# Two of four high parts in each similarity layer made by GpSimd in place of ScalarE

## The chip, the cores and the metric

The kernel runs on the 8 cores of one Trainium2 chip, each with its own quarter of one of two images. The metric is the device time of the slowest core in microseconds (us). Engines: TensorE (PE; its weight loads are PEld), VectorE (DVE), ScalarE (ACT), GpSimd (POOL), and SyncE (SP), whose queue issues all DMAs.

## The reference, cut to what is computed

The input x is 2 images of 64x64 pixels with 64 channels. Four layers follow each other, each added to x after a group norm: a masked 3x3 convolution, two similarity layers, and a gated one-dimensional convolution. The change lies in the two similarity layers:

```python
def _L1_conv_ref(x, W):
    t = jnp.einsum('bhwc,cd->bhwd', x, W).reshape(B, hw, C)
    xf = x.reshape(B, hw, C)
    inv_norm = jax.lax.rsqrt(jnp.maximum(jnp.sum(xf * xf, axis=-1, keepdims=True), EPS))
    xn = xf * inv_norm
    sim = jnp.einsum('bic,bjc->bij', xn, xn)
    sim = jnp.power(jax.nn.relu(sim), GAMMA)      # GAMMA = 2
    y = jnp.einsum('bij,bjc->bic', sim, t)
    return y.reshape(B, H, Wd, C)
...
x = x + _L0_conv_ref(_gn(x), L0_conv_kernel, L0_conv_bias)
x = x + _L1_conv_ref(_gn(x), L1_conv_W)
x = x + _L2_conv_ref(_gn(x), L2_conv_W)
x = x + _L3_conv_ref(_gn(x), L3_conv_W_in, L3_conv_conv_w, L3_conv_conv_b, L3_conv_W_out)
```

So each layer makes unit vectors xn of 4096 pixels, the 4096x4096 products between them, squares the positive ones and uses them as weights for sums over t.

## The kernel before

**Tiles.** Every core computes both similarity layers for its whole image. The 4096 pixels stand as two halves of 2048 (partitions 0 to 63 and 64 to 127 of X and Xn), and a half as four chunks of 512. A unit vector is kept as two 16-bit parts: the high part is Xn rounded to 16 bits, the low part is what the rounding left. The high parts of the first half are written to partitions 0 to 63 of XS, the low parts to partitions 64 to 127; XR holds them the other way round, so that products of both kinds come out of two matmuls (L1060, L1068).

**The opening of a layer.** `unit_vectors(i)` on VectorE (L742) makes chunk i of Xn for both halves from a factor in PSUM and Hn in SBUF. `high_part(i)` on ScalarE (L550) makes the high part of the first half's chunk i, and `low_part(i)` on VectorE (L748) subtracts it from Xn; both of its inputs lie in SBUF. For chunk 0, further copies put both parts into XR at once (L552, L752); for the other chunks SP's queue does that by DMA (L427, L428). The second half's parts are both made by GpSimd (L489, L491), which first waits until VectorE has finished its two squares (`whole_ready`), and SP moves them (L447, L449).

**Blocks.** The products are cut into blocks of 512 by 512 pixels, `STEPS` of them in an order made up front (`BLOCKS`). Of each block TensorE makes the products (`similarities`, two pairs of PSUM banks in turn), ScalarE takes the positive part in two halves (`relu`, L562, into R), and ScalarE squares it (L572) into P; the first two blocks are squared by VectorE (`whole_square`, L781). TensorE then makes the weighted sums with P (L1099). As products are symmetric, a block off the diagonal is used twice: VectorE transposes its 32x32 squares (`turn_quads`, L768), SP's queue puts them in place by four DMAs (`place_quads`, L438), and TensorE makes the turned sums (L1119).

**What sets the order.** Each engine runs its instructions in the order written, and waits on semaphores. TensorE makes the products of three blocks ahead before the first weighted sums. The products of block n of the first column (n = 0 to 3) need the low part of chunk n, so the first four blocks follow the four low parts. ScalarE's order at the opening is high_part(0), a copy of values, high_part(1), first half of relu(0), high_part(2), second half of relu(0), high_part(3), then relu(1) and so on. VectorE's order is unit 0, low 0, unit 1, unit 2, low 1, unit 3, low 2, square of block 0, low 3, square of block 1, then transposes; in the first layer two instructions of `output_scales` (L671, two inputs from SBUF) stand behind the first transpose. In SP's queue the copies of the first half's chunks come first, then those of the second half's chunks, with the first two sets of `place_quads` among them, then all other sets.

Of the kernel before, what the change touches and what calls it, by code (L numbers as in the profile page):

```python
# [17 lines left out]
ALU = mybir.AluOpType  # L18
# [3 lines left out]
B, IMG, C = 2, 64, 64  # L22
# [10 lines left out]
BANK = 512  # L33
CHUNKS = HT // BANK
# [147 lines left out]
SQUARED_BY_ACT = (slice(0, BANK), slice(BANK, 2 * BANK), slice(2 * BANK, 2 * BANK + BANK // 2))  # L182
SQUARED_BY_DVE = (slice(3 * BANK, HT), slice(2 * BANK + BANK // 2, 3 * BANK))
SPREAD_BANK = 4
VALUES_BEHIND_SPREAD = 1

def spread_place(i, tile):

    return SPREAD_BANK + tile, slice(i * 128, (i + 1) * 128)  # L190

# [27 lines left out]
def chunk(n):  # L219
    return slice(n * BANK, (n + 1) * BANK)  # L220
# [42 lines left out]
def build(nc, x, x_strips, constants, placed_weights, w_in, dw_w, dw_b, w_out, out):  # L263
    with ExitStack() as ctx:
# [3 lines left out]
        def sem(name):  # L268
            return ctx.enter_context(nc.semaphore(name))

        X = sb("X", [HC, HT])
        Xn = sb("Xn", [HC, HT])
        Hn, Hsq = sb("Hn", [HC, HT]), sb("Hsq", [HC, HT])
        XS = sb("XS", [128, T], F16)
# [5 lines left out]
        ones = sb("ones", [128, 128])  # L280
# [78 lines left out]
        bc_ready, xn_ready = sem("bc_ready"), sem("xn_ready")  # L359
        hi_ready = [sem(f"hi{h}_ready") for h in range(HALVES)]  # L360
        lo_ready = [sem(f"lo{h}_ready") for h in range(HALVES)]
        first_hi_crossed, first_lo_crossed = sem("first_hi_crossed"), sem("first_lo_crossed")
        keys_moved = [sem(f"keys{i}_moved") for i in range(CHUNKS)]
        queries_moved = [None] + [sem(f"queries{i}_moved") for i in range(1, GROUPS)]
# [94 lines left out]
        @block.gpsimd  # L459
        def _(pool):  # L460
            nc.gpsimd.memset(ones[:], 1.0).then_inc(ones_ready, 1)  # L461
            nc.gpsimd.memset(row_of[:], 0.0).then_inc(row_of_zeroed, 1)
            pool.wait_ge(row_of_zeroed, 1)
            for a in range(HTILES // NORM_PACK):
                view = row_of[:, a * NORM_PACK:(a + 1) * NORM_PACK, :].rearrange("r k (h c) -> r k h c", h=HALVES)
                nc.gpsimd.affine_select(out=view, in_=view, compare_op=ALU.not_equal, fill=1.0, base=-a * HALVES,
                                        pattern=[[-32, NORM_PACK], [-1, HALVES], [0, C]],
                                        channel_multiplier=1).then_inc(rows_of_ready, 1)

            pool.wait_ge(consts_loaded, 16)
            pool.wait_ge(placed_loaded, 16)
            for side, ky in enumerate((0, 2)):
                for k in range(SEAMS):
                    nc.gpsimd.tensor_tensor(conv_seam[:, side, k, :], conv_w[:, ky, :],
                                            mask[:, k:k + 1].to_broadcast([128, C]), ALU.mult).then_inc(seam_w_ready, 1)

            nc.gpsimd.tensor_tensor(w_sq[:], w_diag, w_diag, ALU.mult).then_inc(wsq_ready, 1)

            rows = half_of(1)
            for layer in range(LAYERS):
                pool.wait_ge(whole_ready, (layer + 1) * SQUARES_BY_DVE)
                for i in range(CHUNKS):
                    cols, at = chunk(i), chunk(CHUNKS + i)
                    pool.wait_ge(xn_ready, layer * CHUNKS + i + 1)
                    one = ones[rows, 0:1].to_broadcast([C, BANK])
                    nc.gpsimd.tensor_tensor(XR[rows, at], Xn[rows, cols], one, ALU.mult).then_inc(hi_ready[1], 1)  # L489
                    pool.wait_ge(hi_ready[1], layer * CHUNKS + i + 1)  # L490
                    nc.gpsimd.tensor_tensor(XS[rows, at], Xn[rows, cols], XR[rows, at], ALU.subtract).then_inc(  # L491
                        lo_ready[1], 1)

        @block.scalar
        def _(act):
# [25 lines left out]
            for layer in range(LAYERS):  # L521
                if layer == 1:

                    act.wait_ge(wtapsT_ready, 1)
                    nc.scalar.activation(w_taps[:].rearrange("p s d -> p (s d)"), PS[:, 3, 0:2 * DI], ACT.Copy)
                    nc.scalar.activation(gate_t[:], PS[0:C, 3, 2 * DI:3 * DI], ACT.Copy)
                    for half in (half_of(0), half_of(1)):
                        nc.scalar.activation(gate_hi[half, :], PS[0:C, 3, 2 * DI:3 * DI], ACT.Copy)
                    nc.scalar.activation(w_outT[:], PS[:, 3, 3 * DI:3 * DI + C], ACT.Copy).then_inc(w_last_ready, 1)
                group_std(layer + 2)  # L530
                act.wait_ge(norm_ready, layer + 2)
                for cols in SQUARED_BY_ACT:
                    nc.scalar.activation(Hsq[:, cols], X[:, cols], ACT.Square, bias=nshift[:],
                                         scale=rstd[:]).then_inc(hsq_ready, 1)
                def copy_values(n):
                    v = VALUES_ORDER[n]
                    if n == 1:
                        act.wait_ge(n2max_ready, layer + 1)
                        nc.scalar.activation(nrm[:], n2[:], ACT.Abs_reciprocal_sqrt).then_inc(nrm_ready, 1)
                    act.wait_ge(t_ready, layer * VALUE_BATCHES + n + 1)  # L540
                    nc.scalar.activation(TW[:, :, v * VBATCH:(v + 1) * VBATCH, :], value_sums(v), ACT.Copy).then_inc(
                        tw_ready, 1)

                for n in range(VALUE_BATCHES - VALUES_BEHIND_SPREAD):
                    copy_values(n)

                def high_part(i):
                    act.wait_ge(xn_ready, layer * CHUNKS + i + 1)
                    cols = chunk(i)
                    nc.scalar.activation(XS[0:C, cols], Xn[0:C, cols], ACT.Copy).then_inc(hi_ready[0], 1)  # L550
                    if i == 0:
                        nc.scalar.activation(XR[C:HC, cols], Xn[0:C, cols], ACT.Copy).then_inc(first_hi_crossed, 1)  # L552

                def relu(step, parts=range(2)):
                    at = layer * STEPS + step
                    if at >= R_SLOTS:
                        wait_squared(act, *divmod(at - R_SLOTS, STEPS))
                    for e in parts:
                        bank = PAIRS[(at * 2 + e) % len(PAIRS)]
                        act.wait_ge(s_ready, at * 2 + e + 1)  # L560
                        cols = columns_of(step, e * HALF_TILES)
                        nc.scalar.activation(tiles_of(Rr[at % R_SLOTS], step, e),  # L562
                                             PS[:, bank:bank + 2, 0:cols].rearrange("p z (c n) -> p z c n", n=HALF_BANK),
                                             ACT.Relu, scale=RELU_SCALE).then_inc(relu_done, 1)

                def square(step):
                    at = layer * STEPS + step
                    act.wait_ge(relu_done, at * 2 + 2)
                    if at >= P_SLOTS:
                        wait_weights_used(act, *divmod(at - P_SLOTS, STEPS))  # L570
                    cols = made_cols(step)
                    nc.scalar.activation(Pp[at % P_SLOTS][:, cols], Rr[at % R_SLOTS][:, cols], ACT.Square).then_inc(sq_done, 1)  # L572

                high_part(0)
                for n in range(VALUE_BATCHES - VALUES_BEHIND_SPREAD, VALUE_BATCHES):
                    copy_values(n)
                high_part(1)
                relu(0, [0])
                high_part(2)
                relu(0, [1])  # L580
                high_part(3)
                for step in range(STEPS):
                    if step + 1 < STEPS:
                        relu(step + 1)
                    if not squared_by_dve(step):
                        square(step)
# [17 lines left out]
        def _(dve):  # L604
# [113 lines left out]
            for layer in range(LAYERS):  # L718
# [25 lines left out]
                def low_part(i):  # L744

                    rows, cols = half_of(0), chunk(i)
                    dve.wait_ge(hi_ready[0], layer * CHUNKS + i + 1)
                    nc.vector.tensor_tensor(XS[C:HC, cols], Xn[rows, cols], XS[rows, cols], ALU.subtract).then_inc(  # L748
                        lo_ready[0], 1)
                    if i == 0:  # L750
                        dve.wait_ge(lo_ready[0], layer * CHUNKS + 1)
                        nc.vector.tensor_copy(XR[rows, cols], XS[C:HC, cols]).then_inc(first_lo_crossed, 1)  # L752
# [149 lines left out]
        def _(pe):  # L902
# [74 lines left out]
            for layer in range(LAYERS):  # L977
# [47 lines left out]
                squared_norms(SQUARED_BY_DVE[1], stop=True).then_inc(n2_ready, 1)  # L1025
                for v in other_values[:-VALUES_BEHIND_SPREAD]:
                    wait_normed(v)
# [216 lines left out]
```

## Time and profile before

| what | us |
|---|---|
| median of the runs | 434.86 |
| fastest run | 434.34 |
| profiled execution, whole | 436.61 |
| profiled execution, span of the slowest core (core 4) | 434.8 |
| spans of the eight cores | 429.4 to 434.8 |

The span is the time from the first to the last instruction of a core. The profile tells for each engine when it was busy and what ended its idle time; all rows below are of core 4, times counted from the span's start. Idle time of an engine that is not the bottleneck costs nothing.

### The profile page before, as it was taken

The numbers are of one execution on the slowest core, as the hardware profiler recorded it, in microseconds if no ns is written. First come the engines' busy times: TensorE is split into PE (matmuls) and PEld (weight loads), VectorE is DVE, ScalarE is ACT, GpSimd is POOL, SyncE is SP. The second block draws the span as 40 slices with busy tenths as digits, with TensorE's granted clock in tenths as the row PEclk, the third lists the DMA queues.
The fourth block names the chain that finished last, engine by engine and source line by source line (L and its number), as shares of the span: only waits on it lengthen the run. The fifth ranks groups of instructions, "written<-read, shape, count | busy, mean of one in ns | idle before, by whom it ended". The sixth has DMA issues, their size and how long they took to land.

```text
span 434.8 us, 5687 instructions; the slowest of 8 cores (429.4 to 434.8 us)
## 1 busy us (share of the span) xinstructions
PE 421.6 (97%) x2156; PEld 171.8 (40%) x2156; DVE 361.8 (83%) x304; ACT 287.0 (66%) x274; POOL 25.0 (6%) x35
## 2 busy tenths in 40 slices
PE   7998899999999999999999899999999999999996
PEld 7766233333333333333357233333333333333374
DVE  2666998898898888979877977899888888878876
ACT  1405997666657966579516996666767866579515
POOL 4200250000000000000000340000000000000000
PEclk9798999999999999999999999999999999999999
DMA  7500168888873988739820268988973888738821
GB/s 204 150 1 2 42 137 199 233 240 206 197 177 78 212 233 214 159 90 199 207 73 2 48 142 202 222 196 224 232 181 76 223 223 206 177 77 219 185 64 24
DMA packets 42043, 67.12 MB, mean 154 GB/s; under 512 B 5344, under 2 KB 11808, under 8 KB 42016
## 3 DMA queue, kind: packets, MB, share of 16 engines
q1 hardware_dynamic: 42016, 66.76, 63.9%
q8 instruction: 17, 0.28, 0.2%
q14 instruction: 10, 0.08, 0.1%
HBM read 3.83 MB, written 0.26 MB: 9 GB/s over the span
## 4 chain that ended last, share of the span: by engine, by line
PE 80%; DVE 5%; DMA 4%; SPq 3%; ACT 3%; issue 2%; POOL 2%; POOLq 0%; DVEq 0%
PE PS L1099 23%; PE PS L1119 22%; PE PS L1060 13%; PE PS L1068 11%; PE PS L944 2%; DMA turned_P<-Pq 2%; PE PS L908 2%; SPq L438 2%; PE PS L985 2%; DMA X<-in_x_dram 2%; DVE X L789 1%; ACT R L562 1%; DVE Pq L768 1%; POOL XR L489 1%; PE PS L1173 1%
## 5 line engine op out<-in xcount | busy, mean ns | idle before, releaser
L768 DVE STREAM_TRANSPOSE Pq<-P 128x2048 f32<-128x2048 f32 (+1 forms) x64 | 234.6, 3679 | 22.5 <-ACT P L572 9.6
L562 ACT ACTIVATE R<-PS 128x1024 f32<-128x1024 f32 (+1 forms) x144 | 137.3, 998 | 84.5 <-PE PS L1068 84.5
L1099 PE MATMUL PS<-P,TW 128*64 128x512 f32 (+1 forms) x560 | 129.0, 581 | 0.0
L572 ACT ACTIVATE P<-R 128x2048 f32<-128x2048 f32 (+1 forms) x68 | 126.3, 1861 | 0.0
L1060 PE MATMUL PS<-XS 128*128 128x512 f16 (+1 forms) x288 | 106.9, 375 | 4.4 <-ACT R L562 3.9
L1119 PE MATMUL PS<-turned_P,TW 128*64 128x512 f32 (+1 forms) x464 | 109.6, 590 | 0.2 <-DMA turned_P<-Pq 0.2
L1068 PE MATMUL PS<-XR,XS 128*128 128x512 f16 (+1 forms) x286 | 106.2, 373 | 0.0
L789 DVE SCALAR_TENSOR_TENSOR X<-PS,y_unscale,X 64x512 f32<-64x512 f32 (+1 forms) x84 | 60.9, 726 | 20.4 <-PE PS L1119 11.0
L1099 PEld LDWEIGHTS PS<-P,TW 128*64 128x64 f32 x560 | 39.5, 137 | 75.4 <-issue 73.4
L1060 PEld LDWEIGHTS PS<-XS 128*128 128x128 f16 x288 | 27.8, 97 | 81.1 <-issue 47.2
L1119 PEld LDWEIGHTS PS<-turned_P,TW 128*64 128x64 f32 x464 | 28.1, 136 | 58.0 <-issue 56.7
L1068 PEld LDWEIGHTS PS<-XR,XS 128*128 128x128 f16 x286 | 28.0, 98 | 22.8
L908 PE MATMUL PS<-ones 128*128 128x128 f32 x160 | 25.6, 330 | 1.0 <-POOL ones L461 1.0
L908 PEld LDWEIGHTS PS<-ones 128*128 128x128 f32 x160 | 24.2, 241 | 1.8 <-POOL ones L461 1.0
L498 ACT ACTIVATE dev<-PS,mv 128x1 f32<-128x1 f32 x4 | 1.0, 261 | 30.3 <-PE PS L914 22.0
L489 POOL TENSOR_TENSOR XR<-Xn,ones 64x512 f16<-64x512 f32 x8 | 8.4, 1048 | 220.0 <-DVE P L781 220.0
L944 PE MATMUL PS<-turned_P,placed 128*64 128x512 f32 (+3 forms) x60 | 10.8, 496 | 0.0
L985 PE MATMUL PS<-w_scaled,Hn 128*128 128x128 f32 x64 | 9.4, 298 | 1.1 <-DVE Hn L631 1.1
L781 DVE TENSOR_TENSOR P<-R 128x2048 f32<-128x2048 f32 x4 | 9.2, 2292 | 0.5 <-ACT R L562 0.4
L491 POOL TENSOR_TENSOR XS<-Xn,XR 64x512 f16<-64x512 f32 x8 | 9.3, 1165 | 0.6
L985 PEld LDWEIGHTS PS<-w_scaled,Hn 128*128 128x128 f32 x64 | 8.2, 204 | 2.2 <-issue 1.6
L610 DVE BATCH_NORM_STATS2 bn<-X 128x6 f32<-128x512 f32 x4 | 2.7, 690 | 5.9 <-DMA X<-in_x_dram 5.9
(109 smaller groups left out, 151.5 us busy)
## 6 DMA issues: line engine op xcount, KB each, us to landing
turned_P<-Pq SPq DMA_DIRECT2D x224, 256.0 KB, 4.6
turned_P<-Pq SPq DMA_DIRECT2D x32, 64.0 KB, 2.1
turned_P<-in_strips_dram SPq DMA_DIRECT2D x3, 512.0 KB, 11.3
XR<-XS SPq DMA_DIRECT2D x20, 64.0 KB, 2.0
X<-in_x_dram SPq DMA_DIRECT2D x4, 256.0 KB, 4.2
turned_P<-in_strips_dram SPq DMA_DIRECT2D x1, 640.0 KB, 9.7
XS<-XR SPq DMA_DIRECT2D x8, 64.0 KB, 3.0
out_dram<-X SPq DMA_DIRECT2D x4, 64.0 KB, 2.0
```

The source lines that it names most:

```text
L489: nc.gpsimd.tensor_tensor(XR[rows, at], Xn[rows, cols], one, ALU.mult).then_inc(hi_ready[1], 1)
L562: nc.scalar.activation(tiles_of(Rr[at % R_SLOTS], step, e), PS[:, bank:bank + 2, 0:cols].rearrange("p z (c n) -> p z c n", n=HALF_BANK), A ...
L572: nc.scalar.activation(Pp[at % P_SLOTS][:, cols], Rr[at % R_SLOTS][:, cols], ACT.Square).then_inc(sq_done, 1)
L768: nc.vector.transpose(Pq[n % Q_SLOTS][:, 0:squares].rearrange("p (b j k r) -> p k j b r", b=QUADS, j=tiles, k=tiles), Pp[at % P_SLOTS][:, ...
L789: ins = nc.vector.scalar_tensor_tensor(out=X[rows, cols], in0=PS[part * C:(part + 1) * C, bank, within], scalar=y_unscale[rows, layer:laye ...
L908: mm(PS[:, 7, 0:128], ones[:], ones[:], start=True, stop=True)
L944: return mm(PS[half_of(h), conv_bank(n, cols), cols], weights, operand(h, ky, cols), start=start, stop=stop)
L985: ins = mm(PS[:, VALUES_ORDER.index(v), i * HC:(i + 1) * HC], Hn[:, k * 128:(k + 1) * 128], w_scaled[:, layer, :], start=True, stop=True)
L1060: mm(PS[:, bank, 0:cols], keys, XS[:, queries], start=True, stop=False)
L1068: ins = mm(PS[:, bank, 0:cols], keys, XR[:, queries], start=False, stop=True)
L1099: ins = mm(sums.rearrange("p (c n) -> p c n", n=HALF_BANK), TW[:, half, tile, :], tiles_of(Pp[at % P_SLOTS], step, jj // HALF_TILES)[:, jj ...
L1119: ins = mm(PS[half_of(jj % 2), bank, cols].rearrange("p (k q r) -> p k q r", q=QUADS, r=QUAD), TW[:, half, tile, :], keys, start=(first an ...
```

## The change

ScalarE makes the high parts of chunks 0 and 1 alone. Those of chunks 2 and 3 are made by GpSimd, ahead of its wait for VectorE's squares, as a product with ones (the operation that it uses for the second half). `low_part` on VectorE waits on a new semaphore for these two chunks.

```diff
+HIGH_BY_ACT = 2
...
+        hi_pool_ready = sem("hi_pool_ready")
...
             for layer in range(LAYERS):
+                for i in range(HIGH_BY_ACT, CHUNKS):
+                    pool.wait_ge(xn_ready, layer * CHUNKS + i + 1)
+                    nc.gpsimd.tensor_tensor(XS[0:C, chunk(i)], Xn[0:C, chunk(i)], ones[0:C, 0:1].to_broadcast([C, BANK]),
+                                            ALU.mult).then_inc(hi_pool_ready, 1)
                 pool.wait_ge(whole_ready, (layer + 1) * SQUARES_BY_DVE)
...
                 high_part(1)
                 relu(0, [0])
-                high_part(2)
                 relu(0, [1])
-                high_part(3)
...
-                    dve.wait_ge(hi_ready[0], layer * CHUNKS + i + 1)
+                    if i < HIGH_BY_ACT:
+                        dve.wait_ge(hi_ready[0], layer * HIGH_BY_ACT + i + 1)
+                    else:
+                        dve.wait_ge(hi_pool_ready, layer * (CHUNKS - HIGH_BY_ACT) + i - HIGH_BY_ACT + 1)
```

## Rows read from the trace of the kernel before

**Rows 1.** The page, busy us, share of the span and instructions of each engine.

```profile
PE 421.6 (97%) x2156; PEld 171.8 (40%) x2156; DVE 361.8 (83%) x304; ACT 287.0 (66%) x274; POOL 25.0 (6%) x35
```

**Rows 2.** Busy time in two stretches: stretch and length, then each engine's.

```profile
66.60:208.00 141.40, 141.40 (x650) 47.49 (x650) 123.11 (x67) 101.00 (x84) 0.00 (x0) 1.00 0.78 188
...
261.00:405.00 144.00, 143.81 (x661) 48.35 (x662) 123.97 (x61) 102.29 (x86) 0.00 (x0) 1.00 0.79 189
```

**Rows 3.** Timeline, first layer's opening: start, length, engine, line, idle before.

```profile
42.52 1.29 DVE L742 TENSOR_TENSOR Xn<-PS,Hn 128x512 f32<-128x512 f32 x2
...
43.25 0.63 ACT L550 ACTIVATE XS<-Xn 64x512 f16<-64x512 f32 x1 [0.52 <-DVE Xn L742]
...
43.91 0.69 DVE L748 TENSOR_TENSOR XS<-Xn,XS 64x512 f16<-64x512 f32 x1
...
44.63 0.69 DVE L742 TENSOR_TENSOR Xn<-PS,Hn 128x512 f32<-128x512 f32 x1
44.69 0.62 ACT L550 ACTIVATE XS<-Xn 64x512 f16<-64x512 f32 x1
...
44.93 0.38 PE L1060 MATMUL PS<-XS 128*128 128x512 f16 x1 [0.80 <-ACT R L562]
...
45.21 1.00 ACT L562 ACTIVATE R<-PS 128x1024 f32<-128x1024 f32 x1
45.35 0.69 DVE L748 TENSOR_TENSOR XS<-Xn,XS 64x512 f16<-64x512 f32 x1
...
45.58 0.38 PE L1068 MATMUL PS<-XR,XS 128*128 128x512 f16 x1
...
46.11 0.62 ACT L550 ACTIVATE XS<-Xn 64x512 f16<-64x512 f32 x1
46.25 2.29 DVE L781 TENSOR_TENSOR P<-R 128x2048 f32<-128x2048 f32 x1 [0.21 <-ACT R L562]
...
46.63 1.92 ACT L562 ACTIVATE R<-PS 128x1024 f32<-128x1024 f32 x2
...
48.57 0.69 DVE L748 TENSOR_TENSOR XS<-Xn,XS 64x512 f16<-64x512 f32 x1
...
49.29 2.29 DVE L781 TENSOR_TENSOR P<-R 128x2048 f32<-128x2048 f32 x1
...
50.02 0.38 PE L1060 MATMUL PS<-XS 128*128 128x512 f16 x1 [0.34 <-ACT R L562]
```

**Rows 4.** Timeline of SP's queue, second layer: transposed squares put in place.

```profile
250.17 4.22 SPq L438 DMA_DIRECT2D turned_P<-Pq  x4
...
264.23 22.03 SPq L438 DMA_DIRECT2D turned_P<-Pq  x19
```

**Rows 5.** Timeline of PE, second layer: turned sums that wait for the third set.

```profile
272.17 1.94 PE L1119 MATMUL PS<-turned_P,TW 128*64 128x512 f32 x8 [0.19 <-DMA turned_P<-Pq]
```

**Rows 6.** Timeline of DVE, first layer: transpose that waits for the third set.

```profile
77.02 4.06 DVE L768 STREAM_TRANSPOSE Pq<-P 128x2048 f32<-128x2048 f32 x1 [2.18 <-DMA turned_P<-Pq]
```

**Rows 7.** Timeline of PE, first layer: turned sums of the third set.

```profile
77.47 1.94 PE L1119 MATMUL PS<-turned_P,TW 128*64 128x512 f32 x8
```

**Rows 8.** Timeline, first layer, around GpSimd's work for the second half.

```profile
51.61 4.07 DVE L768 STREAM_TRANSPOSE Pq<-P 128x2048 f32<-128x2048 f32 x1
51.66 1.04 POOL L489 TENSOR_TENSOR XR<-Xn,ones 64x512 f16<-64x512 f32 x1 [34.69 <-DVE P L781]
...
55.02 1.16 POOL L491 TENSOR_TENSOR XS<-Xn,XR 64x512 f16<-64x512 f32 x1
...
55.56 1.82 DVE L671 SCALAR_TENSOR_TENSOR w_pow<-w_sq,consts 128x128 f32<-128x128 f32 x2
...
56.15 1.08 POOL L489 TENSOR_TENSOR XR<-Xn,ones 64x512 f16<-64x512 f32 x1
```

**Rows 9.** Views of lines L671 and L735: ns of one, least, median, most.

```profile
L671 DVE SCALAR_TENSOR_TENSOR w_pow<-w_sq,consts x2: 772/948/1125, 55.6 to 56.3; 128x128 f32<-128x128 f32 x2
...
L735 DVE SCALAR_TENSOR_TENSOR inv<-nrt,nrm x2: 291/292/293, 38.9 to 233.4; 128x128 f32<-128x128 f32 x2
```

## The prediction

> **What bounds the kernel now.** I read the page first: TensorE is busy for 97% of the span, GpSimd for 6% [rows 1]. Then the busy time by stretches: in the long middle of each layer TensorE has no gap, 141.40 of 141.40 us in the first layer and 143.81 of 144.00 in the second [rows 2]. So the change can't make a layer's middle shorter; it can only move the moment at which the middle begins, or open gaps in it. The third view is therefore the timeline of the first layer's opening [rows 3]; the second layer's opening repeats it within 0.05 us. In what follows, low(i), unit(i) and high(i) are the helpers' instructions for chunk i, relu(s, e) is half e of block s, square(0) and square(1) are the two squares by VectorE (L781).
>
> The order in [rows 3]: VectorE runs unit(1) and unit(2) together until 42.52 + 1.29 = 43.81, low(1) at 43.91, unit(3) at 44.63, low(2) at 45.35 to 46.04, square(0) at 46.25 to 48.54, low(3) at 48.57 to 49.26, square(1) at 49.29 to 51.58. ScalarE has high(1) at 43.25 to 43.88, high(2) at 44.69, relu(0, 1) at 45.21, high(3) at 46.11, relu(1, 0) at 46.63. The fourth block's products start at 50.02, when a relu frees their bank, 0.76 us after low(3), which they need too. So TensorE is bound here by the turns between relu and products, and VectorE's chain low(2), square(0), low(3), square(1) lies close behind it.
>
> Two things hang on the end of square(1). First, VectorE's transposes, and behind them SP's queue: in the second layer it issues the first set from 250.17 and, with the chunks' copies and the second set in between, the third set from 264.23 [rows 4]. TensorE waits 0.19 us for that third set at 272.17 [rows 5]: no slack. In the first layer the third set landed at 77.00 (the transpose it releases starts at 77.02 [rows 6]) and TensorE wanted it at 77.47 [rows 7]: slack 0.47. Second, GpSimd's own work, which starts at 51.66, 0.08 us after square(1), having idled 34.69 us [rows 8].
>
> **The change, part by part.**
>
> Removed from ScalarE: high(2) and high(3), each of which pushes what follows by 0.52 us (44.69 to 45.21, 46.11 to 46.63 [rows 3]), so at most 1.04 us a layer. relu(0, 1) could start at 44.69. relu(1, 0) can't gain the whole: its products (44.93 on) end at 45.58 + 0.38 = 45.96, so it would start at about 46.00, 0.63 earlier.
>
> Added on GpSimd: two copies of 64x512 a layer. The nearest row is the same operation on the other half of the partitions, 1.04 us (L489 [rows 8]). If nothing got in its way, high(2) would run from 43.81 + 0.08 = 43.89 to 44.93, ahead of low(2)'s old start at 45.35, and high(3) from 45.40 to 46.44, ahead of low(3)'s: the added waits would cost nothing, hidden by VectorE's unit(3) and square(0).
>
> But something gets in the way. In the first layer VectorE runs L671 twice while GpSimd computes. Its duration there is 772 and 1125 ns; L735, the same operation on the same shape with two inputs from SBUF, takes 292 ns when GpSimd is idle [rows 9]. The ends explain it. GpSimd's L491 ends at 55.02 + 1.16 = 56.18 and the first L671 at 55.56 + 0.77 = 56.33; the next L489 ends at 56.15 + 1.08 = 57.23 and the second L671 at 55.56 + 1.82 = 57.38 [rows 8]. Both times VectorE ends 0.15 us behind the end of GpSimd's instruction, that is, it stood still while GpSimd worked and then needed 0.15 of its 0.29 us (0.14 of its start was covered). The transpose with one input at 51.61, beside the same GpSimd work, takes 4.07 us [rows 8], as against 4.06 with GpSimd idle [rows 6]: it is not held. So I price: a VectorE operation with two SBUF inputs that finds GpSimd at work ends its own duration less 0.14 after GpSimd's end (low: 0.69 - 0.14 = 0.55; square: 2.29 - 0.14 = 2.15), and a GpSimd copy that waits for VectorE likewise ends about 0.90 (1.04 - 0.14) after it. unit(i) has one input in PSUM, so by the transpose's row it goes free.
>
> The Trainium skill ("SBUF — State Buffer", section Who interferes with whom) speaks against this change in the same sense: a VectorE instruction with two SBUF inputs contends with a GpSimd instruction that reads SBUF, and the one that comes second is blocked for the whole of the first. Without that rule the sum would be the -0.83 us of rival two below; with it, it is the sum that follows. The rows of L671 agree (0.15 us behind the end).
>
> Now the openings with turns taken, in the first layer's times. GpSimd's high(2) starts at 43.89, and low(1) is ready at 43.91: GpSimd is first by 0.02 us. This is the thinnest point of the forecast. Then:
> - high(2) 43.89 to 44.93; low(1) ends at 44.93 + 0.55 = 45.48 (before 44.60, +0.88). The second block's products start at about 45.54 rather than 44.93 and end 1.03 later, at 46.57; relu(1, 0) starts at 46.61 (before 46.63). ScalarE's gain is used up here.
> - unit(3) 45.51 to 46.20. low(2) follows after the usual 0.03, at 46.23, ahead of high(3), which is released at 46.20 + 0.08 = 46.28: low(2) ends at 46.92.
> - high(3) has waited since 46.28, square(0) asks at 46.95: high(3) goes first and ends at 46.92 + 0.90 = 47.82. square(0) ends at 47.82 + 2.15 = 49.97 (before 48.54, +1.43).
> - low(3) 50.00 to 50.69, square(1) 50.72 to 53.01 (both +1.43).
> - The fourth block's products need low(3): with 0.06 for the hand-over (twice the 0.03 between ScalarE's end at 43.88 and low(1)) 50.69 + 0.06 = 50.75 against 50.02: TensorE is 0.73 later, and its later work moves with it.
>
> What is queued behind the added waits: behind low(2) and low(3) on VectorE stand square(0) and square(1), the transposes and so SP's sets. The first layer's third set lands at 77.00 + 1.43 = 78.43, TensorE wants it at 77.47 + 0.73 = 78.20: a gap of 0.23, so 0.73 + 0.23 = 0.96 us for the first layer. In the second layer there is no slack, so the whole 1.43. GpSimd's old work for the other half starts 1.43 later in both layers, and its copies leave SP ahead of sets that move by as much: nothing more. Sum: 0.96 + 1.43 = 2.39 us.
>
> The profiled execution took 436.61 us with a span of 434.8, 1.8 around it; the median of the runs is 434.86. The sum makes a span of 437.2, an execution of 439.0 with the profile, and a median of 434.86 + 2.39 = 437.2 us.
>
> The order of turns inside this case has bounds: if square(0) got ahead of high(3), low(3) would wait for high(3): square(0) to 49.24, high(3) to 50.14, low(3) to 50.86 and square(1) to 53.18, TensorE +0.90, square(1) +1.60, in all about 2.7. If high(3) got ahead of low(2) as well as of square(0), low(2) would end about 0.9 later still and the sum by the same steps would be about 2.8. With 0.5 us between undisturbed medians (434.34 to 434.86), this case holds 436.6 to 438.2.
>
> **The rivals.**
>
> One: VectorE's low(1) gets in before high(2). Recorded starts 0.02 us apart don't settle who asks first, and L489 at 56.15 took only 1.08 while L671 was still at work until 56.33, so GpSimd asks for its operands later than its recorded start. Then low(1) ends at 44.60 as before, high(2) at 44.60 + 0.90 = 45.50, high(3) follows at once until 46.50 and holds low(2) to 47.05, square(0) to 49.37, low(3) to 50.09, square(1) to 52.41 (+0.83). TensorE's fourth block starts at 50.15 (+0.13), since relu(0, 1)'s gain is kept but low(3) is late. First layer: third set 77.83 against 77.60, so 0.13 + 0.23 = 0.36; second layer 0.83. Sum 1.19: 436.1 us.
>
> Two, on the other side: the engines don't hold each other here (L671 would have been slow for a cause of its own). Then the cover stated above holds: low(2) is where it was, square(0) starts at 46.07 rather than 46.25 (bound by low(2), no longer by relu(0, 1)), square(1) ends 0.18 earlier, and relu and products run 0.65 earlier from relu(1, 0) on. First layer -0.65 (the third set, 0.18 earlier, has 0.47 of slack to give); second layer only -0.18, since TensorE then waits for the set. Sum -0.83: 434.0 us. It decides if low(1) keeps its 0.69 us beside high(2). Against it stand both L671 rows.
>
> Three: the freed ScalarE time is worth nothing and GpSimd's copies hide wholly (0 us, 434.9). [rows 3] speak against it: relu(1, 0) does follow high(3) without a gap. I count it with rival two.
>
> **How the numbers follow.** Forecast case 0.55 (437.2), rival one 0.27 (436.1), rivals two and three 0.15 (434.0 to 434.9), something unseen 0.03. An 8-in-10 range leaves out the tails of the first and part of rival two: 434.2 to 438.4. All cases lie within 1% of the time before, and 2% (8.7 us) is about what a measurement of this kernel can tell from no change: same 0.96. Slower by more, 0.03, would need a third set of waits through the middle of a layer; faster by more, 0.01, has no mechanism, as TensorE's middle is full.
>
> **What would show it.** In the profile after: low(1) near 1.57 us instead of 0.69 (right) or at 0.69 (rival one or two); square(0) near 3.0 instead of 2.29 (forecast), or low(2) near 1.5 and square(0) at 2.29 (rival one); the start of the fourth block's products relative to unit(1), 7.50 us before, at 8.23, 7.63 or 6.85; the wait for the third set in the second layer, 0.19 before, near 0.9. The forecast is wrong if all of L742, L748 and L781 keep their durations, or if TensorE's middle opens gaps elsewhere.

## The result and the profile after

The kernel after takes 436.91 us (median of 6 runs), the kernel before 434.61 in the same comparison: the ratio is 1.0048, with an interval of 1.0028 to 1.0067. So GpSimd's copies cost about 2.1 us (1.2 to 2.9), less than the 2% that the prediction calls a change. The forecast of 2.39 us (437.2) lies inside the interval, rivals two and three outside it, and rival one's 1.19 us just below its lower end. Ratios compare only runs in which no die was held at a lower granted clock (here 436.50 to 437.06 us after and 434.22 to 435.20 before); in the last four comparisons no run was free of that, the kernel before's included, so of those only the traces of cores 2 and 3 are used.

The opening of the first layer in the kernel after, slowest core again core 4 (start, length, engine, line, idle before). Compare [rows 3]; unit is L746 now, low L755, square L788, relu L568, high on GpSimd L488, products L1067.

```profile
39.77 1.29 DVE L746 TENSOR_TENSOR Xn<-PS,Hn 128x512 f32<-128x512 f32 x2
...
41.03 1.91 ACT L568 ACTIVATE R<-PS 128x1024 f32<-128x1024 f32 x2
41.14 1.03 POOL L488 TENSOR_TENSOR XS<-Xn,ones 64x512 f16<-64x512 f32 x1 [25.85 <-DVE Xn L746]
41.16 1.56 DVE L755 TENSOR_TENSOR XS<-Xn,XS 64x512 f16<-64x512 f32 x1
...
42.75 0.69 DVE L746 TENSOR_TENSOR Xn<-PS,Hn 128x512 f32<-128x512 f32 x1
...
42.78 0.39 PE L1067 MATMUL PS<-XS 128*128 128x512 f16 x1 [1.40 <-DVE XS L755]
...
43.48 0.69 DVE L755 TENSOR_TENSOR XS<-Xn,XS 64x512 f16<-64x512 f32 x1
43.52 1.53 POOL L488 TENSOR_TENSOR XS<-Xn,ones 64x512 f16<-64x512 f32 x1 [1.35 <-DVE Xn L746]
...
43.85 1.94 ACT L568 ACTIVATE R<-PS 128x1024 f32<-128x1024 f32 x2 [0.92 <-PE PS L1075]
...
44.19 3.02 DVE L788 TENSOR_TENSOR P<-R 128x2048 f32<-128x2048 f32 x1
...
47.24 0.68 DVE L755 TENSOR_TENSOR XS<-Xn,XS 64x512 f16<-64x512 f32 x1
...
47.95 2.29 DVE L788 TENSOR_TENSOR P<-R 128x2048 f32<-128x2048 f32 x1
...
47.98 0.39 PE L1067 MATMUL PS<-XS 128*128 128x512 f16 x1 [1.07 <-DVE XS L755]
...
50.33 1.04 POOL L495 TENSOR_TENSOR XR<-Xn,ones 64x512 f16<-64x512 f32 x1 [5.27 <-DVE P L788]
```

The hold stands in the durations, not in any wait: low(1) takes 1.56 us where it took 0.69, square(0) 3.02 where it took 2.29, and GpSimd's second copy, which came behind low(2), 1.53 instead of 1.03. No row names a releaser for this; the engine counts as busy. ScalarE, which was to be relieved, idles 0.92 us for products at 43.85 instead.

Behind the opening, two rows of the timeline of PE answer to [rows 7] and [rows 5], the turned sums of the third set in the first and the second layer:

```profile
76.09 1.94 PE L1126 MATMUL PS<-turned_P,TW 128*64 128x512 f32 x8 [0.58 <-DMA turned_P<-Pq]
...
272.11 1.94 PE L1126 MATMUL PS<-turned_P,TW 128*64 128x512 f32 x8 [0.68 <-DMA turned_P<-Pq]
```

The busy time in the two stretches of [rows 2], columns as there, reads after the change:

```profile
66.60:208.00 141.40, 140.82 (x647) 47.34 (x644) 123.12 (x69) 99.28 (x83) 0.00 (x0) 1.00 0.79 189
261.00:405.00 144.00, 143.32 (x660) 48.23 (x658) 123.47 (x62) 101.77 (x85) 0.00 (x0) 1.00 0.80 189
```

In core 4 TensorE's middle has one gap a layer, and each is that one wait: 141.40 - 140.82 = 0.58, where there was none, and 144.00 - 143.32 = 0.68, where there was one of 0.19. Other cores also wait for the second set in the second layer: five of the eight, 0.18 to 0.65 us, and none before the change. In core 6:

```profile
257.36 1.94 PE L1126 MATMUL PS<-turned_P,TW 128*64 128x512 f32 x8
...
263.49 1.94 PE L1126 MATMUL PS<-turned_P,TW 128*64 128x512 f32 x8 [0.65 <-DMA turned_P<-Pq]
...
269.55 1.94 PE L1126 MATMUL PS<-turned_P,TW 128*64 128x512 f32 x8 [0.57 <-DMA turned_P<-Pq]
```

One reading would mislead here. The slowest cores' spans are 434.8 before and 434.7 after, and the profiled executions took 436.61 and 436.57 us: no difference. But core 4 began unit(1) at 42.52 before and at 39.77 after. What came earlier differs by some microseconds between cores and executions: in core 4 the last part of the input was there 1.35 us earlier in the execution after, and TensorE's granted clock between 10 and 15 us was 0.66 instead of 0.54. Counted from the first layer's unit(1) to the last instruction, in each core's timeline, the mean of the eight cores is 392.4 us before and 395.3 after, 2.9 more; that is at the upper end of what the times allow. Times called "from unit(1) to the end" below are this mean. Times called "after unit(1)" count from the start of unit(1) of the same layer.

### The profile page after: what moved, and what is told of

It reads as the page before. It is cut to its first block, busy times and chain, and to the rows that moved or that the text cites. A ratio compares the mean times of both kernels' runs of the same rounds, so it can differ in the third digit from the quotient of the medians.

```text
span 434.7 us, 5687 instructions; the slowest of 8 cores (432.0 to 434.7 us)
## 1 busy us (share of the span) xinstructions
PE 418.5 (96%) x2156; PEld 168.9 (39%) x2156; DVE 364.6 (84%) x304; ACT 285.1 (66%) x270; POOL 29.9 (7%) x39
## 4 chain that ended last, share of the span: by engine, by line
PE 73%; DVE 10%; DMA 5%; SPq 4%; ACT 3%; issue 2%; POOL 2%; POOLq 0%; DVEq 0%; ACTq 0%
PE PS L1126 21%; PE PS L1106 21%; PE PS L1067 11%; PE PS L1075 10%; DMA turned_P<-Pq 4%; DVE Pq L775 3%; PE PS L951 2%; SPq L440 2%; PE PS L915 2%; PE PS L992 2%; DVE XS L755 2%; DVE P L788 1%; DVE X L796 1%; DMA X<-in_x_dram 1%; DVE Xn L746 1%
## 5 line engine op out<-in xcount | busy, mean ns | idle before, releaser
L568 ACT ACTIVATE R<-PS 128x1024 f32<-128x1024 f32 (+1 forms) x144 | 137.1, 998 | 88.9 <-PE PS L1075 88.9
L1067 PE MATMUL PS<-XS 128*128 128x512 f16 (+1 forms) x288 | 107.0, 376 | 6.1 <-DVE XS L755 5.3
L1067 PEld LDWEIGHTS PS<-XS 128*128 128x128 f16 x288 | 27.8, 97 | 81.8 <-issue 45.3
L915 PE MATMUL PS<-ones 128*128 128x128 f32 x160 | 23.0, 307 | 1.0 <-POOL ones L463 1.0
L915 PEld LDWEIGHTS PS<-ones 128*128 128x128 f32 x160 | 21.6, 219 | 1.8 <-POOL ones L463 1.0
L488 POOL TENSOR_TENSOR XS<-Xn,ones 64x512 f16<-64x512 f32 x4 | 5.1, 1283 | 206.2 <-DVE Xn L746 206.2
L788 DVE TENSOR_TENSOR P<-R 128x2048 f32<-128x2048 f32 x4 | 10.6, 2654 | 0.1
```

Of the source, the lines that this page charges most:

```text
L568: nc.scalar.activation(tiles_of(Rr[at % R_SLOTS], step, e), PS[:, bank:bank + 2, 0:cols].rearrange("p z (c n) -> p z c n", n=HALF_BANK), A ...
L788: nc.vector.tensor_tensor(Pp[at % P_SLOTS][:, cols], relu, relu, ALU.mult).then_inc(whole_ready, 1)
L915: mm(PS[:, 7, 0:128], ones[:], ones[:], start=True, stop=True)
L1067: mm(PS[:, bank, 0:cols], keys, XS[:, queries], start=True, stop=False)
```

## The experiments

The theory is called turns: a VectorE operation with two SBUF inputs stands still while a GpSimd instruction reads SBUF, and the reverse; the late low(3) delays the products, the late square(1) the sets of transposed squares. The first rival is hand-over: GpSimd's copy is slower than ScalarE's 0.62 us, and VectorE waits for it.

**Copies that nobody waits for.** The kernel before, with the same copies on GpSimd into a spare tile:

```diff
+                for i in (2, 3):
+                    pool.wait_ge(xn_ready, layer * CHUNKS + i + 1)
...
+                    nc.gpsimd.tensor_tensor(spare[0:C, :], Xn[0:C, chunk(i)], ones[0:C, 0:1].to_broadcast([C, BANK]),
+                                            ALU.mult).then_inc(spare_made, 1)
                 pool.wait_ge(whole_ready, (layer + 1) * SQUARES_BY_DVE)
```

> The kernel before, with all its high parts on ScalarE, and GpSimd makes the same two copies a layer at the same places, but into a spare tile that nobody reads or waits for. Theory (turns): a VectorE operation with two SBUF inputs stands still while GpSimd reads SBUF. Then low(1) takes 1.56 us instead of 0.69, square(0) 3.0 instead of 2.29, the fourth block's products start 8.2 us after unit(1) instead of 7.5, and the kernel is about 2.3 us slower than before, as with the change itself. Rival (hand-over): the change costs because GpSimd's copy is slower than ScalarE's and VectorE waits for its semaphore. Then copies that nobody waits for cost nothing: 434.6, every VectorE duration as before.

Measured: ratio 1.0059 (1.0037 to 1.0081); 395.3 us from unit(1) to the end, as with the change; the fourth block's products at 8.21 us after unit(1). The views of its lines (ns of one: least, median, most) for low and square:

```profile
L756 DVE TENSOR_TENSOR XS<-Xn,XS x8: 684/685/1560, 38.8 to 243.0; 64x512 f16<-64x512 f32 x8
...
L789 DVE TENSOR_TENSOR P<-R x4: 2291/2655/3019, 44.3 to 243.7; 128x2048 f32<-128x2048 f32 x4
```

Nobody waits for these copies, ScalarE keeps its four high parts, and the whole cost is there. The hand-over rival falls: what costs is that the copies run at that place.

**Fills instead of copies.** The same, but GpSimd only writes. Against the run before it (spare is 128x1152 in 32 bits now, and GpSimd waits for its second fill before it goes on):

```diff
...
-                    nc.gpsimd.tensor_tensor(spare[0:C, :], Xn[0:C, chunk(i)], ones[0:C, 0:1].to_broadcast([C, BANK]),
-                                            ALU.mult).then_inc(spare_made, 1)
+                    nc.gpsimd.memset(spare[:], 0.0).then_inc(spare_made, 1)
```

Measured: ratio 0.9993 (0.9978 to 1.0009); 392.5 us from unit(1) to the end. Low and square in the views of their lines:

```profile
L756 DVE TENSOR_TENSOR XS<-Xn,XS x8: 684/684/686, 39.0 to 241.0; 64x512 f16<-64x512 f32 x8
...
L789 DVE TENSOR_TENSOR P<-R x4: 2291/2292/2293, 43.7 to 241.7; 128x2048 f32<-128x2048 f32 x4
```

GpSimd's fill in the groups of its engine (count, busy us, mean ns, idle before):

```profile
L490 POOL MEMSET spare<- 128x1152 f32 x4 | 4.2, 1057 | 204.2 <-DVE Xn L750 204.2
```

As long as a copy, at the same place, and no VectorE operation is held. So GpSimd's being at work and its writing don't hold; what the copy has and the fill lacks is reading, as the theory has it. The Trainium skill ("SBUF — State Buffer", section Who interferes with whom) says the same: not against an instruction that only writes. The fill is also another operation than the copy; no run here has a GpSimd instruction that does the same work without reading.

**Half the copy.** The first experiment with copies of 64x256.

> As the run with copies into a spare tile, with copies of half the size (64x256, about 0.53 us each). Theory: low(1) is held to about 1.05 us, square(0) starts and ends about 0.45 us later than before, square(1) too. But the fourth block's products still wait for relu, not for low(3), so they start at 7.5 us after unit(1) as before; the first layer has slack for the later set, the second loses 0.4: about 435.0 in all, not half of the 2.3 but a fifth. Rival (cost in proportion to the held time): about 1.1 us slower, 435.7.

Measured: ratio 1.0018 (1.0002 to 1.0034); 393.7 us from unit(1) to the end, 1.3 more than before. The views of the lines of low and square:

```profile
L756 DVE TENSOR_TENSOR XS<-Xn,XS x8: 685/685/1137, 39.7 to 242.1; 64x512 f16<-64x512 f32 x8
...
L789 DVE TENSOR_TENSOR P<-R x4: 2292/2440/2592, 44.7 to 242.8; 128x2048 f32<-128x2048 f32 x4
```

A copy of half the size takes 0.605 us alone, not the 0.53 expected, so low(1) is held to 1.14 and square(1) ends 0.57 late. The fourth block's products start at 7.49 us after unit(1), as before: the first 0.7 us of lateness of low(3) are covered by the turns of relu and products. What is paid comes through the sets: the third set's sums in the second layer, late by 0.1 us in the mean of the cores before (against 25.6 us after the first weighted sums, where nothing waits), are late by 1.2. That is more than the 0.57 by which square(1) is late; why is not shown. The interval holds both the expected 0.4 and the rival's 1.1 us; the start of the products speaks for the theory, the size of the wait was underestimated.

**Order forced.** The change, with high(2) held back until low(1) is done:

```diff
                     pool.wait_ge(xn_ready, layer * CHUNKS + i + 1)
+                    if i == HIGH_BY_ACT:
+                        pool.wait_ge(lo_ready[0], layer * CHUNKS + 2)
```

> The change with one more wait: GpSimd's high(2) starts only when low(1) is done, so low(1) can't be held. Theory: low(1) 0.69 us; high(2) from 2.15 to 3.2 us after unit(1)'s start, high(3) right behind it and ahead of low(2), which is held to about 1.5 us; square(0) 2.29, square(1) ends 1.05 later than before, the fourth block's products start at 7.8 instead of 7.5 (8.2 with the change); about 1.6 us slower than before, 436.2, so some 0.7 better than the change. Rival (low(1)'s hold is the whole cost): back to 434.6 or a little below.

Measured: ratio 1.0056 (1.0034 to 1.0078). The timeline of its opening (core 2; unit(1) at 40.19, low L757, square L790):

```profile
41.58 0.69 DVE L757 TENSOR_TENSOR XS<-Xn,XS 64x512 f16<-64x512 f32 x1
...
42.29 0.69 DVE L748 TENSOR_TENSOR Xn<-PS,Hn 128x512 f32<-128x512 f32 x1
42.41 2.03 POOL L490 TENSOR_TENSOR XS<-Xn,ones 64x512 f16<-64x512 f32 x2 [25.90 <-DVE XS L757]
...
43.47 1.51 DVE L757 TENSOR_TENSOR XS<-Xn,XS 64x512 f16<-64x512 f32 x1 [0.49 <-POOL XS L490]
...
45.02 2.29 DVE L790 TENSOR_TENSOR P<-R 128x2048 f32<-128x2048 f32 x1
```

The hold moves as expected: low(1) free at 0.69, low(2) held to 1.51, square(0) free. unit(3), with one input in PSUM, takes its usual 0.69 beside high(2) (row at 42.29): it is not held, as the prediction took for granted. square(1) ends 1.11 late, the fourth block's products start at 7.89. The opening is the better by 0.31 us in each layer. From unit(1) to the end it is 394.9 us, 0.4 less than with the change; the comparison of times can't tell so little (1.0056 against 1.0048). The expected 1.6 us over before (1.0037) lies at the edge of the interval, but ratio and trace both say 2.4: the waits for sets are as long as with the change. That the hold of low(1) is the whole cost falls in any case.

**High(3) alone on GpSimd** (`HIGH_BY_ACT = 3`, high_part(2) back on ScalarE).

> One part of the change alone: GpSimd makes only high(3), ScalarE high(2) as before. Theory: low(1) and low(2) keep 0.69 us, as no GpSimd work is beside them or it comes second; high(3) waits for low(2) and ends near 4.4 us after unit(1), square(0) is held and ends near 6.56 (6.01 before), square(1) 0.55 later than before; relu(1, 0) starts 0.5 earlier, the fourth block's products near 7.33 (7.5 before), the first weighted sums 0.15 earlier. The later third set costs more than that: 0.3 to 0.9 us slower than before. Rival (half the change, half the cost): 1.2 us slower, with low(1) or low(2) held.

Measured: ratio 1.0043 (1.0026 to 1.0061), 1.9 us; 393.7 us from unit(1) to the end, 1.3 more than before. That is more than expected. The rival's 1.2 us lies in the interval, but its condition fails: neither low(1) nor low(2) is held. The timeline (core 7; unit(1) at 40.79):

```profile
43.62 0.69 DVE L756 TENSOR_TENSOR XS<-Xn,XS 64x512 f16<-64x512 f32 x1
...
43.66 1.53 POOL L488 TENSOR_TENSOR XS<-Xn,ones 64x512 f16<-64x512 f32 x1 [27.74 <-DVE Xn L747]
...
44.51 2.84 DVE L789 TENSOR_TENSOR P<-R 128x2048 f32<-128x2048 f32 x1 [0.21 <-ACT R L568]
...
48.12 0.39 PE L1068 MATMUL PS<-XS 128*128 128x512 f16 x1 [0.40 <-DVE XS L756]
```

The opening is as calculated: low(1) and low(2) free, square(0) until 44.51 + 2.84 - 40.79 = 6.56 us after unit(1), products at 7.33 and the first weighted sums 0.14 to 0.20 earlier than before. Yet the kernel is slower: square(1) is 0.55 late, and the third set's sums are late by 0.5 us in the first and 1.1 us in the second layer, in the mean of the cores (0.1 and 0.1 before). A layer whose sums begin earlier and whose sets come later pays at the sets.

**The third set first in SP's queue**, to take the second path of the cost away. The edit moves two sets: the third goes ahead of the last chunk's copies, and the second, which stood there, ahead of the third chunk's:

```diff
-QUADS_AHEAD_OF = (1, 3)
+QUADS_AHEAD_OF = (1, 2, 3)
```

> The change, and in SP's queue the third set of transposed squares goes ahead of the last chunk's two copies instead of behind them (1.7 us earlier). Theory: the cost has two parts, the products of the fourth block that start 0.7 us later in each layer because of low(3), and the wait for the third set that grows because square(1) is 1.4 us late. The order takes the second part alone: no wait for the third set in either layer, the fourth block's products still at 8.2 us after unit(1), about 1.3 us slower than before instead of 2.3. Rival (all of it comes through the products, the wait for the set is a shadow of it): no change from the kernel after, 2.3 us slower.

> The kernel before with the same order in SP's queue. Theory: it had hardly a wait for the third set (0.1 to 0.4 us in some cores), so it gains 0 to 0.3 us: 434.5, the same. Rival (the order itself saves time wherever it stands, so that the run of the change with it tells nothing of the change's wait): about 1 us faster.

> GpSimd makes only high(3), and SP's queue has the third set ahead of the last chunk's copies. Theory: both costs of the change are then gone, and ScalarE's freed time shows: the first weighted sums 0.15 us earlier in each layer, no wait for the third set: 0.3 to 0.6 us faster than before, which is within the error of such a comparison. Rival (GpSimd's work beside VectorE costs by itself, wherever it stands): slower than before by 0.5 us or more.

Measured, ratios to before: the change with it 1.0053 (1.0034 to 1.0071); before with it 1.0006 (0.9989 to 1.0023); high(3) alone with it 1.0007 (0.9992 to 1.0022). The last is a gain on 1.0043, the first none on 1.0048. The first's trace (slowest core, 7; timeline of PE, turned sums of sets one to five in the first layer) shows why:

```profile
63.75 1.94 PE L1126 MATMUL PS<-turned_P,TW 128*64 128x512 f32 x8
...
69.17 1.94 PE L1126 MATMUL PS<-turned_P,TW 128*64 128x512 f32 x8
...
74.70 1.94 PE L1126 MATMUL PS<-turned_P,TW 128*64 128x512 f32 x8
...
81.60 1.94 PE L1126 MATMUL PS<-turned_P,TW 128*64 128x512 f32 x8 [1.41 <-DMA turned_P<-Pq]
...
87.02 1.94 PE L1126 MATMUL PS<-turned_P,TW 128*64 128x512 f32 x8
```

The third set is in time now, and the fourth is late: the last chunk's copies stand between them. The wait was moved by one set. In core 7 it is longest; in the mean of the cores it is 0.40 us in the first layer and 0.19 in the second, where the change had 0.28 and, for sets two and three together, 1.14. So most of the second layer's wait did go: from unit(1) to the end it is 394.2 us, 1.1 less than with the change. The times don't show that (1.5 to 3.1 us over before, which leaves out the expected 1.3), so by the times alone the second path stayed open.

**Sets two to five ahead** of the third and last chunk's copies:

```diff
-QUADS_AHEAD_OF = (1, 3)
+QUADS_AHEAD_OF = {1: (0,), 2: (1, 2, 3), 3: (4,)}
...
```

> The change, and SP's queue issues the sets of transposed squares two to four ahead of the third chunk's copies and the fifth ahead of the last chunk's. With the third set alone moved ahead, the wait in the traces went to the fourth set (0.2 to 1.4 us in most cores), and the kernel stayed 2.3 us slower. Theory (the wait is for sets that are late as a train, since all are issued behind square(1)): no wait for sets three to six in any core, so what remains is the late start of the sums, 0.7 us a layer: 1.2 to 1.4 us slower than before. Rival (late landings of another cause, as contention among DMAs, that any order meets): waits of 0.3 us and more at some set in most cores, 2 us slower or more.

> GpSimd makes only high(3), with the same order in SP's queue. Theory: the sums start 0.15 us earlier in each layer and don't wait for sets: 0.4 us faster than before, which such a comparison can hardly tell from nothing. Rival as in the run of the change with this order: waits at some set remain, and it is no faster than before.

> The kernel before with the same order in SP's queue. Theory: it had waits of 0.1 us a layer in the mean, so it gains 0 to 0.2 us: the same. Rival (the order itself is worth more, by which the run of the change with it would be misread): 0.8 us faster or more.

> The change with sets two to five ahead of the third and the last chunk's copies in SP's queue, once more, as the first comparison was disturbed on one die. Theory: sums start 0.7 us later in each layer than in the kernel before, no wait for sets three to six in any core: 1.2 to 1.4 us slower than before. Rival (late landings of another cause, which any order meets): waits of 0.3 us and more in most cores, 2 us slower or more.

These four give no verdict in times: medians of 459.84 and 460.61 us for the change with the order, 458.27 for high(3) alone and 458.78 for before, beside 458.55 (460.16 for the second) for the kernel before. Cores 2 and 3 of the first three had a granted clock of 1.00 from unit(1) on. The change with this order, core 2, in the stretches of [rows 2]:

```profile
66.60:208.00 141.40, 141.40 (x651) 47.58 (x650) 123.78 (x70) 101.53 (x84) 0.00 (x0) 1.00 0.79 189
261.00:405.00 144.00, 144.00 (x663) 48.55 (x663) 124.81 (x62) 103.47 (x85) 0.00 (x0) 1.00 0.78 189
```

Not a gap in either middle. (In core 3 the sixth set of the first layer still waits 0.26 us, so "no wait in any core" is not met.) From unit(1) to the end, mean of cores 2 and 3: the change 395.2 us, the change with this order 393.4, the kernel before 392.4, before with this order 391.9, high(3) alone with this order 391.9. So in these cores 1.8 of the change's 2.8 us go with the order, and 1.0 stays, where the theory expected 1.2 to 1.4. Set beside the kernel before with the same order, the change costs 1.5 us, near the 1.40 of its later sums (0.73 and 0.67). High(3) alone is no faster than before with that order, though its sums begin earlier. The repetition of the first (e9b) had a granted clock of 0.99 in these two cores and took 396.1 us, which can't be set beside the others; its sets three to five don't wait there either, the sixth waits 0.52 us in core 3. Two cores of one execution are a reading, not a verdict.

## Why the prediction was right, point by point

The forecast case came out, step by step. Times in us after unit(1) (before: from [rows 3], unit(1) at 42.52; forecast: its times less 42.52; after: from the rows above less 39.77):

| end or start | before | forecast | after |
|---|---|---|---|
| low(1) ends | 2.08 | 2.96 | 2.95 |
| low(2) ends | 3.52 | 4.40 | 4.40 |
| high(3) ends | 4.21 | 5.30 | 5.28 |
| square(0) ends | 6.02 | 7.45 | 7.44 |
| square(1) ends | 9.06 | 10.49 | 10.47 |
| fourth block's products start | 7.50 | 8.23 | 8.21 |

- **The price of a held operation**, read from the two L671 [rows 8, 9], was the term that carried all others: the held operation ends its own duration less 0.14 us after GpSimd's end. low(1) ended 0.55 after high(2) (42.72 - 42.17), square(0) 2.16 after high(3) (47.21 - 45.05). That GpSimd's instruction makes the hold by itself is shown by the unread copies; that it is its reading, by the fills, with the reserve made there.
- **The thin point**, who is first, fell as forecast: GpSimd's recorded start 41.14, VectorE's 41.16. The 0.02 us stand so in all eight cores and both layers. The forced order shows much of what the other outcome gives: the hold goes to low(2). Its square(1) ends 0.27 us later than rival one has it (10.16 against 9.89), and it came out 0.4 us below the change, not the 1.2 by which rival one lies below the forecast.
- **Rival two** (no hold, 0.83 us faster) is out by low(1)'s 1.56. **Rival three** (copies wholly hidden, 0 us) is out too: the interval begins at 1.2 us. ScalarE's freed 1.04 us brought nothing: relu(1, 0) starts at 43.85, 4.08 after unit(1), against 4.11 before.
- **The direct term**, 0.73 us a layer, measured 0.73 and 0.67 (first weighted sums, all cores). In the second layer the fourth block's products had started at 7.55 before, not at the first layer's 7.50.
- **The term of the third set** was right in the sum and mis-sized in its parts; that the sum fits so well is partly luck. Forecast: a new wait of 0.23 in the first layer and one of 0.89 (0.19 + 1.43 - 0.73) instead of 0.19 in the second. Core 4 shows 0.58 and 0.68: 0.73 + 0.58 + 0.67 + 0.68 - 0.19 = 2.47 us against the 2.39 forecast, the first wait 0.35 longer than forecast and the second 0.21 shorter. In the mean of the cores the lateness grew by 0.26 and 1.14 (sets two and three together), in all 2.8 with the direct term, near the 2.9 by which the stretch from unit(1) to the end grew. The forecast let all that stands behind square(1) move by the same 1.43 us and took one core's landing times for fixed. Counted from square(1)'s end, the transpose that the third set releases started in the second layer 26.04 us later before and 26.49 after (25.73 and 25.57 in the first; means of the cores): 0.45 us that square(1) does not explain, and whose cause stays open. In the second layer the third set's sums start 26.4 to 27.2 us after the first weighted sums, as against 25.6 where nothing waits.
- The same step failed in the expectations of the runs with half the copy, with high(3) alone and with the third set first: sets were taken one by one, where the whole train of them follows square(1).

What was not tried: a version that takes ScalarE's load away without any read by GpSimd. No kernel here is measurably faster than the one before.

## What to carry to other kernels

An idle GpSimd is not a free engine: an instruction of it that reads SBUF stops VectorE's operations with two SBUF inputs (here 0.69 became 1.56 us, and 2.29 became 3.02), and the stop shows as a longer duration, without a wait. Before moving work there, find in the trace an operation of VectorE whose duration differs between a moment with GpSimd at work and one without; here two instructions of 0.29 us that took 0.77 and 1.13 gave the whole price. And where one engine is full, count what starts its full stretch and each transfer that keeps it full, from a common instruction on, not by spans.

## What the runs showed of the hardware that was not expected

- A GpSimd copy that comes second waits as VectorE does: 1.53 us instead of 1.03 behind a low part of 0.69.
- A GpSimd fill of 1.06 us beside the same VectorE operations does not hold them: 684 to 686 ns for all eight low parts.
- Halving GpSimd's copy from 512 to 256 columns takes it from 1.03 to 0.605 us, not to half: an estimate from these two: 0.18 us are fixed (2 x 0.605 - 1.03).
- Landings of the sets (four DMAs of 256 KB) scatter between the cores of one execution, where the engines' own times in the opening agree within 0.01 us. In the second layer the third set's sums start 26.39 to 27.17 us after the first weighted sums in the kernel after, and 26.21 to 27.62 with the copies that nobody waits for. A slack behind DMAs that is smaller than that is no slack.
